# Batch 0 first by halves, later projections inside the first max pass, routing in single steps in the group loop

## The chip, the cores and the metric

One Trainium2 chip, one of its cores. The metric is the device time of one execution in microseconds, as the median of several runs. The profile is one further execution of the same program.

## The reference, cut to what matters

```python
x = L0_attn_x                                   # (4, 1024, 128), fp32
xn = layernorm(x)                               # no scale, no shift, eps 1e-5
q, k, v = heads(xn @ Wq + bq), heads(xn @ Wk + bk), heads(xn @ Wv + bv)   # 16 heads of 8
att = q @ k.T / sqrt(8) + alibi                 # alibi = -slope[h] * (1023 - key)
att = where(causal, att, finfo.min)
a = softmax(att) @ v @ Wo + bo
logits = xn @ Wr                                # 8 experts, top 2, softmax over the two
h = silu(xn @ Wg[e]) * (xn @ Wu[e])             # Wg, Wu: 128 x 512
f = sum over the two experts of weight * (h @ Wd[e]) / sqrt(12)
out = x + a + f
```

## The kernel before, in words

All engines run one program each, ordered by semaphores; nothing is planned by a compiler. The work is 4 batches of 1024 tokens. Attention is cut into 16 groups, each of one batch and four heads. A query-key product is taken in bf16 with q and k split into three bf16 parts each. The parts of a head lie as 72 rows of a stack (`qs`, `ks`), and below them lie rows for the alibi parts, 24 rows of zeros, three rows for the negated maxima and 25 rows that mask the diagonal blocks.

**Prologue** (lines 779 to 905 on VectorE, 1021 to 1060 on TensorE). For each batch in turn VectorE and ScalarE normalise 1024 tokens (`norm`), TensorE transposes them (L1029), takes the routing logits (L1036), the queries and keys (L1044) and the values (L1051). ScalarE copies the transposed tokens (L633) and writes the queries and keys twice, in fp32 and in bf16 (L646). VectorE makes the two lower parts of the queries (L806 to L810), GpSimd those of the keys (L533 to L537). SyncE stores the parts in HBM (L428, eight stores for each batch) and loads them back as stacks (`load`, L412 to L417, seven loads for half a group). Then VectorE alone does the routing arithmetic for all 4096 tokens (L848 to L905): the two best experts, their weights, and with two counting matmuls (L1058, L1059) the slot of each token at its experts. ScalarE issues nine writes that clear the slot table (`slots<-padrow`, L655).

**First max pass.** Group 0's row maxima come first: 38 fills of a PSUM bank by TensorE (`chunk`, L1071), each read by VectorE (`read_chunk`, L919 and L924). Four banks are passed round, so TensorE is at most four fills ahead of VectorE.

**Group loop.** In step i of 38 of group g, TensorE fills a bank with group g + 1's `chunk(g + 1, i)`, then one with group g's `scores(g, i + 3)` (L1100), and at fixed steps come value products (`products`, L1118) and transposes. ScalarE takes exponentials (L687), GpSimd zeroes the upper half of diagonal blocks (L586). The maxima go by a transpose, a negation on ScalarE, four small GpSimd operations (`split_maxima`) and three SyncE transfers each (`place_maxima`, L446) into the stack of the next scores: those of the first half before step 35 of the group ahead, those of the second half before step 8 of the group itself. VectorE ends a group's maxima with `join_maxima` (L929); the stretches of the groups below run from join to join. SyncE's order in group g is `place_maxima(g, 1)`, `place_maxima(g + 1, 0)`, three expert weights in groups 1 to 8 (L453 to L455), `load(g + 2, 0)` and `load(g + 2, 1)`. Chunks of group g + 2 begin with the first step of group g + 1 and wait for that load. GpSimd, after the fourth diagonal block, copies the next group's values (L542) and scatters four token tiles into the slot table (`scatter`, L573 to L577: three copies and one indirect transfer each).

**Behind the loop** come the output projection and 71 tiles of expert work in slots, then the sum of both.

The lines that set the order around the change:

```python
PRODUCTS_AT = (5, 7, 10, 14, 18, 23, 27, 31, 37, 37, 37, 40)
LATE_MAXIMA, EARLY_MAXIMA, LAST_RESULT, FIRST_RESULT = 1, 18, 9, 23
...
if h == 0 and u in (0, 4):
    pe.wait_ge(s_load[g % 2][u // 4], g // 2 * GROUP_LOAD + GROUP_LOAD)
```

Of the kernel before, what the change touches and what calls it, by code (L numbers as in the profile page):

```python
# [14 lines left out]
P = 128  # L15
# [5 lines left out]
HG = 4  # L21
# [9 lines left out]
ROW_ZERO = ROW_ONE + PARTS  # L31
ROW_MAX = 99
# [95 lines left out]

def turns_in_order():
# [6 lines left out]
    for g in range(G):  # L136
        ahead = g + 1 < G
        for i in range(FILLS):
            if ahead:
                turns.append(("chunk", g + 1, i))  # L140
            if i == LATE_MAXIMA:
                turns.append(("maxima", g, 1))
            if i == EARLY_MAXIMA and ahead:
                turns.append(("maxima", g + 1, 0))
# [17 lines left out]
def constants(nc):  # L162
# [19 lines left out]
    fixed_k[ROWS - ROW_ONE:] = np.where(i[None, :] >= edge, huge, 0)  # L182
    before = np.where(i[:, None] < i[None, :], 0x3F80, 0).astype(np.uint16)
# [7 lines left out]
def build(nc, x, Wq, bq, Wk, bk, Wv, bv, Wo, bo, Wr, Wg, Wu, Wd, out):  # L191
# [8 lines left out]
    with ctx:  # L200
# [6 lines left out]
        def sems(name, n=2):  # L207
# [5 lines left out]
        xn = sb("xn", [P, NT * C])  # L213
# [6 lines left out]
        xb = [weights[:, 0:T], weights[:, T:2 * T]]  # L220
        sq = weights[:, 2 * T:3 * T]
        xt = [weights[:, 3 * T:4 * T], weights[:, 4 * T:5 * T]]
        full = [weights[:, 5 * T:6 * T], weights[:, 6 * T:7 * T]]
# [5 lines left out]
                 for a in (weights[:, 9 * T:12 * T], prob_sb[:, 0:3 * T])]  # L229
# [15 lines left out]
        stat = sb("stat", [P, 5, BT])  # L245
# [10 lines left out]
        negated = [rt_all[0:HG * QT, i * P:(i + 1) * P] for i in range(2)]  # L256
        mrest = [rt_all[0:HG * QT, (2 + i) * P:(3 + i) * P] for i in range(2)]
        raw = rt_all[:, 4 * P:4 * P + 2 * HG * QT * (HD + 1)].rearrange("p (f m w) -> p f m w", f=2, w=HD + 1)
# [10 lines left out]
        stage = [sb(f"stage{i}", [P, ROW]) for i in range(2)]  # L269
        stage_idx = [sb(f"stage_idx{i}", [P, 1], u32) for i in range(2)]  # L270
        padrow = sb("padrow", [P, PAD, ROW])

        row_in = [sb(f"row_in{i}", [P, ROW]) for i in range(4)]
        row_t = [sb(f"row_t{i}", [P, P]) for i in range(2)]
# [4 lines left out]
        y_out = [sb(f"y_out{i}", [P, C]) for i in range(2)]  # L279
        y_idx = [sb(f"y_idx{i}", [P, 1], u32) for i in range(4)]  # L280

        xres = vall
        at_sb = [prob_sb[:, i * HALF:(i + 1) * HALF] for i in range(2)]
# [4 lines left out]

        s_const, s_bias, s_fixed, s_ones, s_pad, s_padded, s_iota = [sem("s_" + n) for n in (
            "const", "bias", "fixed", "ones", "pad", "padded", "iota")]  # L290
        s_x, s_rest, s_part2, s_part3, s_split = [sems("s_" + n) for n in ("x", "rest", "part2", "part3", "split")]
# [31 lines left out]

        block = ctx.enter_context(nc.Block())
        CONST = 12 * 16
        GROUP_LOAD = 7 * 16

        def wait_apart(eng, waited, count):

# [942 lines left out]
```

## Time and profile before

| | |
|---|---|
| median of 3 runs | 780.47 us (780.19 to 782.0) |
| the profiled execution's own time | 784.78 us |
| its span, mean granted clock of TensorE | 783.0 us, 0.949 |
| TensorE busy, share of the span | 711.6 us, 91% |
| VectorE | 575.1 us, 73% |
| ScalarE | 455.6 us, 58% |
| GpSimd | 328.5 us, 42% |

How to read it: busy time is the union of the instructions of an engine, and a wait is idle time. PE is the matmul side of TensorE, PEld its weight loads, DVE is VectorE, ACT ScalarE, POOL GpSimd, SP SyncE; SPq are the transfers that SyncE issues. L1071 is line 1071 of the kernel. PEclk is the granted clock as a share of full speed: 1.00 is 2.4 GHz, 0.50 is 1.2 GHz, and a value between is a mean over both. The chain of waits goes back from the last instruction to what released each. A timeline row with x5 merges five like instructions from the first one's start to the last one's end.

### The profile page before, as it was taken

Reading aid. Unit: us, or ns where it says so; the run is one execution under the profiler, and the core shown is the slowest. Engines: PE = TensorE matmul, PEld = TensorE weight load, DVE = VectorE, ACT = ScalarE, POOL = GpSimd, SP = SyncE. Lnnn points to the kernel's source line nnn. Section 1 sums busy time; section 2 is a strip of 40 time slices with the busy share of each in tenths; the row PEclk is TensorE's granted clock in tenths of the full one; section 3 lists DMA queues with packets and bytes.
Section 4 is the critical chain, followed back from the end, with each engine's and each line's share of the span. In section 5 each row is a group of like instructions: output and inputs, shape, how many; then the busy total and the mean of one; then the engine's idle time right before and its main releaser. Section 6 shows DMA issues by size and latency. Waiting matters only on the chain.

```text
span 783.0 us, 17890 instructions
## 1 busy us (share of the span) xinstructions
PE 711.6 (91%) x5681; PEld 442.8 (57%) x5682; DVE 575.1 (73%) x1702; ACT 455.6 (58%) x963; POOL 328.5 (42%) x625
## 2 busy tenths in 40 slices
PE   3974599989999999999999999998899999999980
PEld 2562134444444444434444544443899999999980
DVE  5696998979888988988898888862455555555535
ACT  3532037867777776777777677777544444444430
POOL 2354024654553554355456446546033333333330
PEclk9976569999999999999999999999999999999995
DMA  7779922144224314413211221104011111111118
GB/s 148 178 191 274 198 51 75 47 80 114 70 61 107 92 42 107 113 52 76 70 47 48 64 77 44 43 10 135 1 49 47 47 47 47 47 47 47 47 39 325
DMA packets 75756, 66.66 MB, mean 85 GB/s; under 512 B 17980, under 2 KB 64188, under 8 KB 75692
## 3 DMA queue, kind: packets, MB, share of 16 engines
q1 hardware_dynamic: 60860, 50.04, 25.3%
q10 hardware_dynamic: 10512, 6.89, 4.1%
q0 software_dynamic: 4320, 8.92, 3.2%
q8 instruction: 34, 0.56, 0.3%
q14 instruction: 30, 0.25, 0.1%
HBM read 41.23 MB, written 24.19 MB: 84 GB/s over the span
## 4 chain that ended last, share of the span: by engine, by line
PE 74%; DVE 9%; DMA 6%; issue 3%; POOL 3%; ACT 3%; SPq 1%; POOLq 0%; ACTq 0%; DVEq 0%
PE ps L1225 16%; PE ps L1071 15%; PE ps L1118 15%; PE ps L1100 14%; PE ps L1235 8%; PE ps L1129 2%; DMA ks<-alibi_parts 2%; DMA qs<-mt 2%; DMA vall<-routed 1%; DVE mx L924 1%; POOL prob_sb L586 1%; DVE junk L919 1%; PE ps L1182 1%; ACT prob_sb L687 1%; PE ps L1044 1%
## 5 line engine op out<-in xcount | busy, mean ns | idle before, releaser
L687 ACT ACTIVATE prob_sb<-ps 128x512 f32<-128x512 f32 (+1 forms) x608 | 307.4, 576 | 108.5 <-PE ps L1100 83.1
L919 DVE CUSTOM_DVE_ANT_0 junk<-ps,causal_sb 128x256 bf16<-128x256 f32 (+3 forms) x512 | 218.5, 486 | 42.2 <-PE ps L1071 39.4
L1071 PE MATMUL ps<-ks,qs 99*128 99x512 bf16 (+3 forms) x768 | 233.2, 341 | 11.2 <-DVE mx L919 7.6
L1100 PE MATMUL ps<-qs,ks 127*128 127x128 bf16 (+4 forms) x1152 | 225.9, 275 | 4.3 <-DMA qs<-mt 2.7
L924 DVE TENSOR_REDUCE mx<-ps 128x1 f32<-128x512 f32 x256 | 157.2, 681 | 6.9 <-PE ps L1071 5.7
L586 POOL TENSOR_SCALAR_AFFINE_SELECT prob_sb<-prob_sb 128x512 f32<-128x512 f32 x128 | 79.8, 636 | 189.2 <-ACT prob_sb L687 189.2
L1118 PE MATMUL ps<-prob_sb,vs 128*32 128x512 f32 (+3 forms) x1536 | 156.8, 496 | 0.7 <-POOL prob_sb L586 0.3
L1071 PEld LDWEIGHTS ps<-ks,qs 99*128 99x128 bf16 x768 | 70.8, 99 | 127.3 <-DVE mx L919 37.5
L1100 PEld LDWEIGHTS ps<-qs,ks 102*128 102x128 bf16 (+1 forms) x1152 | 101.6, 98 | 70.2 <-ACT prob_sb L687 11.2
L1225 PE MATMUL ps<-row_t,prob_sb 128*128 128x128 f32 x1136 | 138.4, 275 | 0.9 <-issue 0.9
L1225 PEld LDWEIGHTS ps<-row_t,prob_sb 128*128 128x128 f32 x1136 | 132.5, 192 | 1.1 <-issue 1.1
L605 POOL DMA_INDIRECT routed<-y_out,y_idx x71 | 68.2, 961 | 148.7 <-DVE y_idx L1005 113.2
L994 DVE TENSOR_TENSOR prob_sb<-ps,prob_sb 128x512 f32<-128x512 f32 x71 | 49.1, 692 | 85.3 <-ACT prob_sb L731 43.9
L1235 PE MATMUL ps<-weights,prob_sb 128*128 x568 | 75.3, 275 | 0.1
L577 POOL DMA_INDIRECT slots<-stage,stage_idx x64 | 64.0, 1000 | 17.8 <-POOL stage_idx L575 17.8
L1235 PEld LDWEIGHTS ps<-weights,prob_sb 128*128 128x128 f32 x568 | 69.1, 192 | 0.5 <-issue 0.5
L1118 PEld LDWEIGHTS ps<-prob_sb,vs 128*32 128x32 f32 x1536 | 33.6, 108 | 53.9 <-issue 30.1
L731 ACT ACTIVATE prob_sb<-ps 128x512 f32<-128x512 f32 x71 | 42.3, 597 | 34.9 <-PE ps L1225 34.9
L963 DVE COPY prob_sb<-weights 128x1024 f32 x71 | 49.3, 695 | 18.0 <-issue 17.7
L737 ACT ACTIVATE y_out<-ps,row_in 128x128 f32<-128x128 f32 x71 | 26.1, 368 | 48.3 <-PE ps L1235 48.3
L712 ACT COPY row_t<-ps 128x128 f32<-128x128 f32 x71 | 18.8, 267 | 26.6 <-PE ps L1182 26.6
L1129 PEld LDWEIGHTS ps<-ident,ot 128*128 128x128 f32 x128 | 14.7, 141 | 15.8 <-issue 13.4
(135 smaller groups left out, 529.0 us busy)
## 6 DMA issues: line engine op xcount, KB each, us to landing
qs<-q_split SPq DMA_DIRECT2D x96, 96.0 KB
ks<-k_split SPq DMA_DIRECT2D x96, 96.0 KB
slots<-padrow ACTq DMA_DIRECT2D x9, 520.0 KB, 10.5
row_in<-slots SPq DMA_DIRECT2D x71, 65.0 KB, 1.8
q_split<-weights SPq DMA_DIRECT2D x10, 256.0 KB, 4.9
q_split<-prob_sb SPq DMA_DIRECT2D x10, 256.0 KB, 4.6
weights<-in_L_attn_x SPq DMA_DIRECT2D x4, 512.0 KB, 5.0
weights<-in_L_ffn_Wg SPq DMA_DIRECT2D x8, 256.0 KB, 3.0
```

Source lines behind the costliest of these rows:

```text
L577: pool.indirect_dma_start(slots[:, :], bass.IndirectOffsetOnAxis(ap=stage_idx[r][:, :], axis=0), stage[r][:, :], None).then_inc(s_scatter[ ...
L586: nc.gpsimd.affine_select(out=first, in_=first, compare_op=ALU.is_ge, fill=0.0, base=0, pattern=[[0, HG], [1, P]], channel_multiplier=-1). ...
L605: pool.indirect_dma_start(routed[:, :], bass.IndirectOffsetOnAxis(ap=y_idx[s % 4][:, :], axis=0), y_out[s % 2][:, :], None).then_inc(s_rou ...
L687: nc.scalar.activation(prob[u % PROBS][:, h:h + heads, 0:n], ps[:, score_bank(g, j), 0:heads * n].rearrange("p (c t) -> p c t", c=heads), ...
L919: ins = nc.vector.tensor_tensor_reduce(out=junk[bank][:, k * n:(k + 1) * n], in0=src, in1=causal_sb[:, HALF - n:HALF], scale=1.0, scalar=N ...
L924: ins = nc.vector.tensor_reduce(dst[:, at:at + 1], src, AX.X, ALU.max)
L963: nc.vector.tensor_copy(wgu[s % 2][:, :].rearrange("p (w x) -> p w x", w=2), both[:, :, bass.ds(e * HID, HID)]).then_inc(s_wgu, 1)
L1071: last = nc.tensor.matmul(ps[:, bank_of("chunk", g, i), k * n:(k + 1) * n], qs[g % 2][0:ROW_MAX, qt // QT, h + k, (qt % QT) * P:(qt % QT + ...
L1100: last = nc.tensor.matmul(ps[:, score_bank(g, j), k * n + lo - q0:k * n + hi - q0], ks[g % 2][0:rows, kt // QT, h + k, (kt % QT) * P:(kt % ...
L1118: last = nc.tensor.matmul(ps[32 * h:32 * h + 32, 6, q0:HALF], vs[g % 2][:, kt, h, :], prob[u % PROBS][:, h, 0:HALF - q0],  start=(kt == 0) ...
L1225: last = nc.tensor.matmul(ps[:, 2 * w + s % 2, j * P:(j + 1) * P], wgu[s % 2][:, at:at + P], row_t[s % 2][:, :], start=True, stop=True)
L1235: last = nc.tensor.matmul(ps[:, 6 + s % 2, 0:C], hid[s % 2][:, j * P:(j + 1) * P], wd_sb[:, bass.ds(e * HID + j * C, C)], start=(j == 0), ...
```

## The change

- Batches 0 to 3 have buffers of their own, and the first 1024 tokens come in two transfers. Mean and variance come from `bn_stats` (eight per batch), then small operations; batches 0 and 1 are normalised on VectorE, batches 2 and 3 on ScalarE.
- Batch 0's queries and keys are projected, split (VectorE alone) and stored by halves. Batch 1 follows. Its splits, and those of batches 2 and 3, are all on GpSimd: batch 1's before the loop, batch 2's in group 0, batch 3's in group 1. The stores of batches 2 and 3 are in SyncE's order of groups 0 and 1, ahead of that group's loads.
- Projections of batches 2 and 3 become 18 pieces on TensorE between the fills of the first max pass.
- The routing arithmetic is cut into single operations: one after every fourth `read_chunk` in groups 0 to 4. The counting matmuls are in group 2.
- The nine writes of the slot table go to SyncE, three in group 0 and two each in groups 1 to 3. The expert weights go to groups 4 to 11.
- Scatters start in group 5, six in a group, straight from the token rows (now 130 columns wide) and an index table, with no copies.
- Constants are loaded by ScalarE's queue, the fixed stack rows as whole rows. The 24 zero rows of a stack are gone. The value bias is added by GpSimd in `copy_values`.

The diff, cut to its core:

```diff
-ROW_ZERO = ROW_ONE + PARTS
-ROW_MAX = 99
+ROW_MAX = ROW_ONE + PARTS
+LATE_PIECES = (4, 5, 10, 11, 12, 13, 14, 16, 17, 19, 20, 22, 23, 24, 26, 27, 29, 30)
+COUNT_GROUP, COUNT_AT = 2, 4
+SCATTER_FROM = 5
+SCATTERS = -(-NT * TOPK // (G - SCATTER_FROM))
+PAD_GROUPS = 4
@@ SyncE
+            for hf in range(2):
+                for s in range(2):
+                    sp.wait_ge(s_part3[s], hf + 1)
+                store_split(0, slice(hf * HALF, (hf + 1) * HALF), s_split_first[hf])
+            for hf in range(2):
+                sp.wait_ge(s_split_first[hf], STORED)
+                load(0, hf)
+            for hf in range(2):
+                load(1, hf)
...
+            store_later_split(1)
...
                 place_maxima(g, 1)
                 if g + 1 < G:
                     place_maxima(g + 1, 0)
-                if g == 0:
-                    sp.wait_ge(s_v_ps, B)
-                if 1 <= g <= E:
-                    expert_weights(g - 1)
+                if g + 2 <= B - 1:
+                    store_later_split(g + 2)
...
+                if PAD_GROUPS <= g < PAD_GROUPS + E:
+                    expert_weights(g - PAD_GROUPS)
...
                     load(g + 2, 1)
...
+                for i in range(g, PAD_LOADS, PAD_GROUPS):
+                    if g < PAD_GROUPS:
+                        sp.dma_start(slots[i * PAD * P:(i + 1) * PAD * P, :].rearrange("(j p) c -> p j c", p=P),
+                                     padrow[:, :, :]).then_inc(s_padded, 16)
@@ GpSimd
+            split_later(1, 0)
...
             copy_values(0)
+            split_later(1, 1)
             split_maxima(0, 0)
...
                             copy_values(g + 1)
...
+                        if g + 2 < B:
+                            for s in range(2):
+                                split_later(g + 2, s)
...
+                        if g >= SCATTER_FROM:
+                            at = (g - SCATTER_FROM) * SCATTERS
+                            for k in range(at, min(at + SCATTERS, NT * TOPK)):
+                                scatter(k)
                         if g + 1 < G:
                             split_maxima(g + 1, 0)
@@ ScalarE
+            deviations(0, 0, 1)
...
+            copy_tokens(0)
...
+            deviations(1, 1, 2)
+            for s in range(2):
+                take_first(0, s)
+            copy_logits(0)
+            for s in range(2):
+                take_first(1, s)
+            take_values(0)
+            copy_tokens(1)
+            copy_logits(1)
+            for s in range(2):
+                take_later(1, s)
+            deviations(2, 2, B)
+            take_values(1)
+            for b in range(2, B):
+                normalise(b)
+            nc.scalar.activation(warm[:, 1:2], warm[:, 0:1], ACT.Exp).then_inc(s_warm, 1)
...
+            for b in range(2, B):
+                copy_tokens(b)
+                copy_logits(b)
+                for s in range(2):
+                    take_later(b, s)
+                take_values(b)
+                if b == 2:
+                    negate_maxima(0, 0)
...
+                    act.wait_ge(s_attn, G)
                     copy_row(Count(0))
@@ VectorE
+            for b in range(2):
+                measure(b)
+                scales(b, b, b + 1)
+                normalise(b)
+            for hf in range(2):
+                for s in range(2):
+                    split_first(hf, s)
+            for b in range(2, B):
+                measure(b)
+            scales(2, 2, B)
...
                         read_chunk(g + 1, i)
+                    if i % 4 == 2:
+                        settled()
+                        next(choosing if g < COUNT_GROUP else placing, None)
+                    if (g, i) == (COUNT_GROUP, COUNT_AT):
+                        take_counts()
@@ TensorE
+            for i in range(2):
+                for s in range(2):
+                    project(0, s, i)
+            pe.wait_ge(s_const, CONST)
+            route(0)
...
             for i in range(FILLS):
                 chunk(0, i)
+                if i in LATE_PIECES:
+                    next(pieces)
```

In `scales`, four or five small operations on 8 or 16 columns follow ScalarE's square root, each after the one ahead has ended. `split_later` is three GpSimd operations over 1024 columns (subtract, cast, subtract). `scatter(k)` waits until the scatter two before it has landed.

## Rows read from the trace of the kernel before

**Rows 1.** The page: its first line
```profile
span 783.0 us, 17890 instructions
```
**Rows 2.** Busy time by stage: stretch, its us, PE, PEld, DVE, ACT, POOL, PEclk, DMA, GB/s
```profile
0.00:69.20 69.20, 47.30 (x192) 32.77 (x193) 47.36 (x93) 29.65 (x36) 26.37 (x24) 0.85 0.79 177
...
69.20:86.40 17.20, 2.31 (x6) 0.72 (x6) 15.91 (x41) 0.23 (x1) 4.24 (x4) 0.56 0.93 273
...
86.40:107.00 20.60, 18.65 (x46) 4.25 (x47) 20.60 (x66) 0.27 (x1) 1.40 (x4) 0.50 0.95 165
...
109.20:135.90 26.70, 26.70 (x208) 12.09 (x210) 23.69 (x82) 19.16 (x40) 14.37 (x33) 0.95 0.18 48
...
163.10:192.50 29.40, 27.40 (x230) 12.35 (x226) 24.46 (x83) 20.50 (x45) 14.18 (x33) 1.00 0.38 88
...
192.50:219.70 27.20, 27.20 (x230) 12.48 (x226) 24.21 (x83) 20.53 (x45) 14.12 (x33) 1.00 0.35 82
```
**Rows 3.** The chain of waits, first 150 us: start us, us, what
```profile
13.02 1.96 PE ps L1029 x8
...
107.16 1.28 PE ps L1100 x6
```
**Rows 4.** Groups by line and shape, ACT, first 69 us
```profile
L633 ACT COPY weights<-ps 128x512 f32<-128x512 f32 x8 | 4.4, 600 | 2.1 <-PE ps L1029 2.0
```
**Rows 5.** Timeline, PE in the prologue: start us, us, what
```profile
28.26 1.95 PE L1036 MATMUL ps<-wr_sb,weights 128*128 128x8 f32 x16 [0.73 <-ACT weights L633]
...
40.44 3.59 PE L1036 MATMUL ps<-wr_sb,weights 128*128 128x8 f32 x16 [1.31 <-ACT weights L633]
...
43.88 3.63 PE L1044 MATMUL ps<-weights,wq_sb 128*128 128x512 f32 x4
```
**Rows 6.** Timeline, issues of SP
```profile
42.86 3.09 SPq L428 DMA_DIRECT2D q_split<-prob_sb  x5
...
126.23 0.49 SPq L412 DMA_DIRECT2D qs<-q_split  x1
...
138.60 14.13 SPq L446 DMA_DIRECT2D qs<-mt  x6
```
**Rows 7.** Busy time by stage, three stretches with transfers
```profile
44.00:48.00 4.00, 4.00 (x7) 1.75 (x7) 3.16 (x6) 0.74 (x1) 1.94 (x1) 0.59 0.95 290
...
80.00:102.00 22.00, 13.98 (x31) 2.90 (x31) 21.45 (x66) 0.27 (x1) 1.40 (x4) 0.50 1.20 215
...
128.00:131.00 3.00, 3.00 (x26) 1.29 (x28) 2.63 (x8) 2.25 (x7) 0.64 (x1) 1.00 0.66 159
```
**Rows 8.** Timeline, POOL and DVE between 67 and 77 us
```profile
67.29 2.41 POOL L533 TENSOR_TENSOR weights<-weights,prob_sb 128x1024 f32<-128x1024 f32 x1 [6.75 <-ACT prob_sb L646]
...
69.77 1.22 POOL L535 CAST prob_sb<-weights 128x1024 bf16<-128x1024 f32 x1
...
71.07 2.18 POOL L537 TENSOR_TENSOR prob_sb<-weights,prob_sb 128x1024 bf16<-128x1024 f32 x1
...
71.75 1.53 DVE L853 TENSOR_SCALAR rs<-rs 128x32 f32<-128x32 f32 x1
...
76.18 0.18 DVE L853 TENSOR_SCALAR rs<-rs 128x32 f32<-128x32 f32 x1
```
**Rows 9.** Timeline, POOL in group 1
```profile
142.85 0.40 POOL L542 COPY vs<-vall 128x256 f32<-128x256 f32 x1
```
**Rows 10.** The page, part 6: issues with KB each and us to landing
```profile
slots<-padrow ACTq DMA_DIRECT2D x9, 520.0 KB, 10.5
...
q_split<-prob_sb SPq DMA_DIRECT2D x10, 256.0 KB, 4.6
```
**Rows 11.** The instructions of tile mt
```profile
DMA to landing us min/median/max: 1.6/1.7/6.7
```
**Rows 12.** Timeline, PE in group 2
```profile
171.75 0.39 PE L1100 MATMUL ps<-qs,ks 102*128 102x512 bf16 x1 [0.37 <-DMA qs<-mt]
```
**Rows 13.** The page, part 5
```profile
L577 POOL DMA_INDIRECT slots<-stage,stage_idx x64 | 64.0, 1000 | 17.8 <-POOL stage_idx L575 17.8
```

More of the change, by code:

```diff
@@ L629, in _, with normalise, copy_tokens @@
+            def normalise(b):
+                act.wait_ge(s_shift, 1)
+                for j in range(BT):
+                    n = b * BT + j
+                    last = nc.scalar.activation(xn[:, n, 0:C], xb[b][:, j * C:(j + 1) * C], ACT.Identity,
+                                                bias=stat[6][:, n:n + 1], scale=stat[3][:, n:n + 1])
+                last.then_inc(s_xn, 1)
+            def copy_tokens(b):
                 for i in range(2):
                     act.wait_ge(s_xt_ps, 2 * b + i + 1)
-                    if b >= 2 and i == 0:
-                        act.wait_ge(s_v_ps, b - 1)
@@ L976, in _ @@
             divide(G - 1)
-            for r in range(TOPK):
-                dve.wait_ge(s_scatter[r], 16 * NT)
+            for k in range(2):
+                dve.wait_ge(s_scatter[k], 16 * NT)
             dve.wait_ge(s_xbo, B)
@@ new lines, in value @@
+            def value(b, i):
+                if i == 0 and b == 1:
+                    pe.wait_ge(s_v, 2)
+                if i == 0 and b >= 2:
+                    pe.wait_ge(s_qk, projected(b, 0))
+                for j in range(4):
+                    at = (4 * i + j) * P
+                    last = nc.tensor.matmul(ps[:, banks_of(b, 3)[i], j * P:(j + 1) * P], xt[b % 2][:, at:at + P],
+                                            wv_sb[:, :], start=True, stop=True)
+                last.then_inc(s_v_ps, 1)
@@ new lines, in _ @@
+            pe.wait_ge(s_ident, 16)
+            for i in range(2):
+                transpose_tokens(0, i)
+            pe.wait_ge(s_wqk, 4 * 16)
+            for i in range(2):
+                for s in range(2):
+                    project(0, s, i)
+            pe.wait_ge(s_const, CONST)
+            route(0)
+            for i in range(2):
+                value(0, i)
+            for i in range(2):
+                transpose_tokens(1, i)
+            route(1)
+            for s in range(2):
+                for i in range(2):
+                    project(1, s, i)
@@ new lines, in _, with later_pieces @@
+            for i in range(2):
+                value(1, i)
+            def later_pieces():
+                for b in range(2, B):
+                    for i in range(2):
+                        transpose_tokens(b, i)
+                        yield
+                    route(b)
+                    yield
+                    for s in range(2):
+                        for i in range(2):
+                            project(b, s, i)
+                            yield
+                    for i in range(2):
+                        value(b, i)
+                        yield
```

578 lines of the change are left out of this document (330 added, 248 removed).

## The prediction, made before the change was run

> **What bounds the kernel now.** I read the page's span first, then the busy time by stage, then the chain of waits of the first 110 us, and last the timelines of the queues and engines that the change touches. The median of three runs is 780.47 us; the profiled execution took 784.78 us with a span of 783.0 us [rows 1], so 1.8 us lie outside the span and the whole stands 4.3 us above the median. I work out a difference in this one execution and take it from the median.
>
> By stage, the four batches' projections fill 69.2 us in which no engine is full; the routing arithmetic then fills 17.2 us with DVE alone (15.91 us busy, PE 2.31); the first max pass fills 20.6 us with DVE busy all the time and the granted clock of PE at 0.50, its lower level [rows 2]. In the chain the first transposes start at 13.02 and the first scores of group 0 at 107.16 [rows 3]. Everything ahead of 107.16 is prologue. Behind it stand sixteen groups: PE is busy in all of a 27.2 us group, DVE in 24.21, POOL in 14.12 [rows 2]. One group of 29.4 us has PE busy for 27.40: 2 us of waiting at its start, for a load that stood behind a weight load. So the prologue has room, and the group loop has nearly none on PE, little on DVE, and a queue of transfers that already arrives just in time.
>
> **The prologue, rebuilt.** Batch 0 loses three passes over its 1024 columns on DVE, and PE no longer waits for all constants, but ACT first issues eleven transfers ahead of its first square root. `bn_stats` and 128-column normalising are not in the trace; the start of PE is bounded by 8 (half of the work ahead of 13.02 [rows 3] gone) and 13 (nothing gained). I take 10.5. Then eight transposes 2 us [rows 3], a copy 0.6 [rows 4], four projections of half a batch at 1.8 each (half of 3.63 [rows 5]) to 20.5. ACT takes the first half at once, but `copy_logits(0)` stands in its queue ahead of the second half, and the routing matmuls come after all four projections: 1.95 us at the higher clock, 3.59 at the lower [rows 5], so 22.5 to 24. The halves thus overlap less than they could. Four ACT copies of 0.6 [rows 4] bring 25 to 26.5, three half-length splits on DVE about 28, eight stores at 0.62 each (3.09 for five [rows 6]) 33. A load takes about 5 us from its first issue (126.23 [rows 6]) to the end of its packets near 131 [rows 7]: 38 to 39 for chunk 0 of group 0.
>
> DVE has a second condition: the deviations of batches 2 and 3 come from ACT after the projections of batch 1, near 36, and five small operations follow on DVE while POOL splits batch 1. Of this the trace shows a price: a 32-column `tensor_scalar` took 1.53 us beside POOL's 2.18 us subtraction, and 0.18 alone [rows 8]. The five cost between 1 us and 12 (two splits of 5.8 us each, every operation behind one of POOL's [rows 8]). I take 5: the trace shows the wait for one kind of operation only. The Trainium skill (SBUF — State Buffer, Who interferes with whom) says more: a DVE operation with two SBUF inputs also waits for the whole of a GpSimd operation that reads SBUF. By that rule nearly all five wait, the term is about 8 instead of 5 and the forecast 772. DVE begins its pass at 43, between 39 and 47.
>
> **The pass itself** takes 20.6 us on DVE alone [rows 2]. Between its fills PE now has, for each of two batches, 2 us of transposes, routing, 3.6 to 7.3 us of projections and about as much of values as of routing [rows 3, 5]. A batch is a chain across PE and ACT: copy, route, project, four ACT copies of 0.6 [rows 4], value into the same bank. I count 13 us a batch, with PE lower in the clock at the start and higher once it is full; ahead of it 5 us until ACT has normalised batches 2 and 3, loaded its table and copied, behind it 4 us of remaining fills: 34 or 35 us, so the first scores at about 77. Bounds: DVE alone gives 64; PE at 0.50 throughout gives 18.65 for the fills [rows 2] and 33 for the pieces, 52 us, so 95. **Gain at 107.16: 30 us** (12 to 43). The routing arithmetic's 17.2 us are inside it.
>
> **What the group loop gives back.** *Stores.* In group 0 POOL starts two splits about 7 us after the join (142.85 against 135.9 [rows 9, 2]); at 5.8 us each [rows 8] and with the maxima's parts it ends near +20. SP has `place_maxima(1, 0)` in front, then eight stores (5 us of issue), then `load(2, 0)`. Eight stores of 256 KB [rows 10] at 290 GB/s [rows 7] are 7 us, the load's packets 3 more [rows 7]: landing at +31, wanted at +26.7. PE waits there in order, with everything behind it: **4.5 us** (2 to 7). Group 1 has the same store, but is already stretched by the next item and hides it.
>
> *Pads.* Three writes of 520 KB [rows 10] now follow `load(2, 1)` on SP, and two in each of groups 1 to 3. They moved 215 GB/s in the trace [rows 7]: 2.5 us each. Behind them in the same queue stands `place_maxima(g + 1, 1)`, whose first issue came 2.7 us after the join (138.60 [rows 6]) and whose rows usually land in 1.7 us and once took 6.7 [rows 11]. I read the queue as one line, as the late load of the 29.4 us group shows [rows 2]. The scores of the second half want them 6 us into a group and already waited 0.37 us (171.75 [rows 12], in the group whose start lost 2 us). With three pads they land about 11 us into group 1: 5 us lost. With two behind a load that ends 2 us into the group: 2 + 5 + 1.7 = 8.7, and with less in the queue ahead 8: 2 us in each of three groups. **11 us** (0 if the small rows pass the pads, 15 if the queue is slower). This is the likeliest loss, because DMA rows rather than engine slack set it.
>
> *Routing steps.* About 41 operations of 0.39 us (15.91 us [rows 2]), nine a group in groups 0, 2 and 3: 3.5 us, which takes DVE from 24.2 to 27.7 in a 27.2 us group. Groups 0 and 1 wait for transfers meanwhile; groups 2 to 4 lose about 1 us each: **3 us** (0 to 9; at the upper end every step starves PE, and those beside POOL's splits wait as in [rows 8]).
>
> *Smaller edits.* The two counting matmuls move into group 2: 0.8 us on PE. Six scatters instead of four a group, without their three copies: 6 us of issue at 1.0 [rows 13] against 4 and copies, between a gain and 2 us, hidden by POOL's 13 idle us [rows 2]; without that cover the causal selects would be late. Weights move from groups 1 to 8 to groups 4 to 11, with the same late loads: nothing. The bias in `copy_values`, the wait on `s_attn` before `copy_row` and the 24 zero rows less in a stack: nothing, as PE streams the same columns, POOL idles, and DVE divides before ACT gets there. In the last group POOL is free some us earlier but ACT ends it: 0 to 1 gained, 0.5 taken.
>
> **Sum:** -30 + 4.5 + 11 + 3 + 0.8 - 0.5 = -11.2 us, 773.6 for the profiled execution, 769 against the median. A measurement of this kernel can tell about 0.3%, 2.3 us, from no change.
>
> **Rivals.** *The queue keeps up* (chance 0.25): the small rows pass the pads, the store costs 2. Then -30 + 2 + 3 + 0.3, 756 us. For it: a load and three weight transfers cost only 2 us [rows 2]. Against it: three weight transfers are under half of the bytes that now stand in line, and a landing of 6.7 us occurred [rows 11]. *The pass hides the pieces* (0.12): scores at 67, a gain of 40, losses of 18.8 as forecast, 759 us. It needs PE at its higher level from the first piece on; against it, 0.50 over the whole old pass [rows 2]. *The clock stays low* (0.13): every fill and piece of the first max pass runs at 1.2 GHz, scores at 93, a gain of 14, losses 18.8: 785 us, slower than before. Its point: it decides if the pass lasts over 45 us from 43, since then the gain is under the losses. For it: PE was busy for 18.65 of 20.6 us and yet at 0.50; against it: it was at 0.95 in group 0 [rows 2], once it had work back to back. *The change does not do what it says* in one place, the halves: that is in the sum already.
>
> **Numbers.** The forecast has 0.50. From the cases: 0.85 faster by over 0.3%, 0.06 within, 0.09 slower. The range runs from 750 (gain of 36 with losses of 6) to 783, and leaves out the fastest rival's far end and most of the low clock's case.
>
> **What would show it.** Right: first scores near 77; a PE wait of 3 to 6 us on a load at the start of group 1; PE waits on the maxima's rows in groups 1 to 4; groups from 5 on at 27 to 28 us. Wrong: groups 0 to 4 at 27 us each (the queue keeps up), DVE without gaps in the pass (pieces hidden), or PE at 0.50 until after 90 (the clock). A wait of POOL's causal selects from group 5 on would show the scatters mispriced.

## The result, and the profile after

The changed kernel takes **833.99 us** (median of four runs, 825.5 to 842.1) against 780.97 us for the kernel before on the same chip: a ratio of 1.064, 95% interval 1.056 to 1.073. I had forecast 769 and a gain. The profiled execution took 836.04 us, span 834.0, so this part compares it with the profiled execution of before, span 783.0 [rows 1]. Executions of one kernel differ among themselves by up to 27 us where it has long stalls (run 5 below) and by 4 us where its stalls are short (run 8), the longer ones at a lower mean clock; a ratio is given only where the runs settle one.

Between the two spans lie 51 us. I call the stretch between two joinings of maxima a group, group 0 beginning at the first. The first joining stands at 113.1 (before 109.2), the last at 572.6 (before 523.1), and behind it 261.4 us follow (before 259.9). So 3.9 us are lost ahead of the loop, where I had put a gain of 30; 45.6 us in the loop, where I had put a loss of 18.8; 1.5 us behind it.

**Ahead of the loop.** The page's first rows, TensorE's busy time and granted clock in 40 slices:

```profile
span 834.0 us, 17876 instructions
...
PE 722.1 (87%) x5681; PEld 445.9 (53%) x5682; DVE 559.4 (67%) x1710; ACT 467.3 (56%) x1003; POOL 303.2 (36%) x441
...
PEclk9956899789997997999999799999999999999995
```

The timeline of ACT and its queue in the first 30 us (start, us, what):

```profile
4.05 0.33 ACTq L671 DMA_DIRECT2D qs<-fixed_q  x1
4.41 9.68 ACTq L671 DMA_DIRECT2D ks<-fixed_k  x1
14.12 10.28 ACTq L674 DMA_DIRECT2D wo_sb<-in_L_attn_Wo  x1
24.43 2.32 ACTq L674 DMA_DIRECT2D bo_row<-in_L_attn_bo  x1
26.78 1.28 ACT L676 ACT_TABLE_LOAD   x1 [26.78 <-issue]
```

The fourth transfer of fixed stack rows keeps ACT for 9.7 us and the next one for 10.3; only then does ACT load the table for the square root that DVE and PE wait for. SP is held as well: its last three loads of x take 29.7 us to issue (6.5 in run 1 below). The timeline of PE, its first matmul and its next long wait:

```profile
31.82 1.94 PE L1201 MATMUL ps<-ident,xn_all 128*128 128x128 f32 x8 [31.82 <-DVE xn_all L931]
...
51.35 2.94 PE L1209 MATMUL ps<-wr_sb,weights 128*128 128x8 f32 x13 [10.90 <-DMA bo_row<-in_L_attn_bo]
```

Before, PE began at 13.02 [rows 3]. The second wait is for a constant that stands in the queue behind the fixed rows. Busy time by stretch (columns as in [rows 2]) shows what the transfers do meanwhile, and then five groups of the loop and the inside of one:

```profile
14.00:24.00 10.00, 0.00 (x0) 0.00 (x0) 0.00 (x0) 0.00 (x0) 0.00 (x0) 1.00 0.06 26
...
113.10:141.00 27.90, 26.67 (x208) 11.01 (x208) 27.65 (x90) 19.50 (x42) 19.51 (x23) 1.00 0.23 71
141.00:184.90 43.90, 33.36 (x218) 13.93 (x222) 29.58 (x89) 20.96 (x43) 19.37 (x23) 0.81 0.57 133
184.90:218.90 34.00, 30.13 (x241) 13.30 (x234) 27.30 (x98) 21.60 (x48) 8.55 (x17) 0.95 0.35 80
...
281.40:308.60 27.20, 27.20 (x230) 12.42 (x226) 24.29 (x84) 20.52 (x45) 14.48 (x23) 1.00 0.31 74
308.60:343.80 35.20, 31.77 (x234) 13.97 (x230) 24.66 (x84) 21.45 (x45) 14.30 (x23) 0.85 0.39 79
...
309.30:312.70 3.40, 0.01 (x1) 0.02 (x2) 0.00 (x0) 0.53 (x2) 0.00 (x0) 0.92 0.85 126
312.70:316.00 3.30, 3.30 (x19) 1.48 (x20) 2.10 (x6) 1.72 (x4) 1.29 (x3) 0.50 0.37 63
316.00:319.00 3.00, 3.00 (x18) 1.46 (x19) 1.74 (x6) 2.16 (x4) 1.37 (x4) 0.50 0.02 4
319.00:322.00 3.00, 3.00 (x22) 1.27 (x18) 1.11 (x4) 0.77 (x2) 0.31 (x1) 0.50 0.00 0
322.00:325.00 3.00, 3.00 (x31) 1.50 (x23) 1.82 (x13) 1.94 (x5) 2.66 (x4) 0.94 0.00 0
```

From 14 to 24 us no engine works, and of the 16 DMA engines 0.06, one sixteenth, is busy, at 26 GB/s.

**In the loop.** The last five rows are what I had no term for. At 309.3 PE is idle for 3.4 us, waiting for keys; then it is busy without a gap, but at 0.50, its lower level of 1.2 GHz, until about 322. The group is 8.0 us longer than its neighbour, and 3.4 of them are the wait. In the kernel before a wait of 1.6 us stood in the same place of a group, and the clock stayed at 1.00 [rows 2]. Transfers under way do not account for the lower clock: from 316 to 322 the DMA engines are busy for 0.02 and 0.00 of the time, and it is still 0.50. What PE waited for in the loop (total us, times, longest):

```profile
PE ps L1284 <- DMA ks<-alibi_parts: 16.3, 6, 7.5
PE ps L1313 <- DMA qs<-mt: 8.1, 6, 3.0
PE ps L1295 <- DVE mx L1085: 2.6, 2, 2.1
```

With two groups of 0.9 and 0.8 not shown it waits 28.7 us; by the same view of the kernel before 5.0. That is 23.7 more. The loop is 45.6 longer, so some 22 us are not waiting: PE is busy for 431.2 us in it, before for 408.6. Most of that is the lower clock, with a little of added work. SP's timeline around the worst place, the change from group 0 to group 1:

```profile
133.44 3.23 SPq L429 DMA_DIRECT2D q_split<-weights  x5
136.71 2.47 SPq L429 DMA_DIRECT2D k_split<-weights  x3
139.22 0.55 SPq L439 DMA_DIRECT2D qs<-q_split  x1
...
146.38 4.80 SPq L506 DMA_DIRECT2D slots<-padrow  x3
151.22 3.47 SPq L471 DMA_DIRECT2D qs<-mt  x3
```

The store of batch 2 stands ahead of the load that PE wants at 140.8, and three pads ahead of the maxima's rows.

### The profile page after: what moved, and what is told of

Same layout as the page of the kernel before. It is cut to its first block, busy times and chain, and to the rows that moved or that the text cites. A ratio compares the mean times of both kernels' runs of the same rounds, so it can differ in the third digit from the quotient of the medians.

```text
span 834.0 us, 17876 instructions
## 1 busy us (share of the span) xinstructions
PE 722.1 (87%) x5681; PEld 445.9 (53%) x5682; DVE 559.4 (67%) x1710; ACT 467.3 (56%) x1003; POOL 303.2 (36%) x441
## 4 chain that ended last, share of the span: by engine, by line
PE 62%; DMA 13%; POOL 5%; issue 4%; ACT 4%; DVE 4%; SPq 4%; ACTq 3%; POOLq 0%; DVEq 0%
PE ps L1453 15%; PE ps L1284 11%; PE ps L1331 11%; PE ps L1313 10%; PE ps L1463 8%; DMA ks<-alibi_parts 4%; DMA bo_row<-in_L_attn_bo 3%; DMA qs<-mt 3%; PE ps L1342 2%; POOL prob_sb L629 2%; DVE mx L1085 2%; ACT prob_sb L795 2%; PE ps L1224 1%; DMA vall<-routed 1%; ACTq L671 1%
## 5 line engine op out<-in xcount | busy, mean ns | idle before, releaser
L1284 PE MATMUL ps<-ks,qs 75*128 75x512 bf16 (+3 forms) x768 | 233.7, 342 | 24.2 <-DMA ks<-alibi_parts 19.0
L1313 PE MATMUL ps<-qs,ks 103*128 103x128 bf16 (+4 forms) x1152 | 232.7, 282 | 9.8 <-DMA qs<-mt 8.4
L1284 PEld LDWEIGHTS ps<-ks,qs 75*128 75x128 bf16 x768 | 72.5, 101 | 141.8 <-DVE mx L1085 31.9
L1313 PEld LDWEIGHTS ps<-qs,ks 78*128 78x128 bf16 (+1 forms) x1152 | 103.9, 101 | 79.4 <-ACT prob_sb L795 11.5
L1453 PE MATMUL ps<-row_out_all,prob_sb 128*128 128x128 f32 x1136 | 138.4, 275 | 0.9 <-issue 0.9
L1453 PEld LDWEIGHTS ps<-row_out_all,prob_sb 128*128 128x128 f32 x1136 | 132.5, 192 | 1.1 <-issue 1.1
L657 POOL DMA_INDIRECT routed<-row_out_all,y_idx x71 | 68.0, 958 | 150.4 <-DVE y_idx L1175 109.5
L620 POOL DMA_INDIRECT slots<-xn_all,slot_of x64 | 62.5, 977 | 25.4 <-DMA slots<-xn_all,slot_of 17.8
L1133 DVE COPY prob_sb<-weights 128x1024 f32 x71 | 49.3, 694 | 18.4 <-issue 18.1
L848 ACT ACTIVATE row_out_all<-ps,row_in_all 128x128 f32<-128x128 f32 x71 | 26.1, 367 | 49.9 <-PE ps L1463 49.9
L1201 PE MATMUL ps<-ident,xn_all 128*128 128x128 f32 x32 | 7.0, 375 | 33.9 <-DVE xn_all L931 31.8
L822 ACT COPY row_out_all<-ps 128x128 f32<-128x128 f32 x71 | 18.8, 266 | 26.8 <-PE ps L1410 26.8
```

What stands on the lines that cost most here:

```text
L620: pool.indirect_dma_start(slots[:, :], bass.IndirectOffsetOnAxis(ap=slot_of[:, n, r:r + 1], axis=0), xn[:, n, :], None).then_inc(s_scatter ...
L657: pool.indirect_dma_start(routed[:, :], bass.IndirectOffsetOnAxis(ap=y_idx[s % 4][:, :], axis=0), y_out[s % 2][:, :], None).then_inc(s_rou ...
L1133: nc.vector.tensor_copy(wgu[s % 2][:, :].rearrange("p (w x) -> p w x", w=2), both[:, :, bass.ds(e * HID, HID)]).then_inc(s_wgu, 1)
L1284: last = nc.tensor.matmul(ps[:, bank_of("chunk", g, i), k * n:(k + 1) * n], qs[g % 2][0:ROW_MAX, qt // QT, h + k, (qt % QT) * P:(qt % QT + ...
L1313: last = nc.tensor.matmul(ps[:, score_bank(g, j), k * n + lo - q0:k * n + hi - q0], ks[g % 2][0:rows, kt // QT, h + k, (kt % QT) * P:(kt % ...
L1453: last = nc.tensor.matmul(ps[:, 2 * w + s % 2, j * P:(j + 1) * P], wgu[s % 2][:, at:at + P], row_t[s % 2][:, :], start=True, stop=True)
```

## The experiments

My theory after this reading had four parts: **A**, a transfer of 31 rows runs on one DMA engine and holds whatever stands behind it on both queues; **C, D, E**, in the loop stores make loads late, pads make maxima's rows late, and six scatters in a row make the next maxima late; and every such stall is paid twice, in waiting and in the clock behind it. The rivals: **B**, ACT simply issues too much ahead of its first work; and DVE's steps of routing, or the bytes themselves, slow the loop wherever they stand.

**1. The fixed rows cut in two.**

```diff
-                    act.dma_start(stacks[par][ROW_ONE:ROWS_DIAG, ...], fixed)
+                    for lo, hi in ((0, 16), (16, ROWS_DIAG - ROW_ONE)):
+                        act.dma_start(stacks[par][ROW_ONE + lo:ROW_ONE + hi, ...], fixed[lo:hi])
```

> The changed kernel with each of its four fixed transfers of 31 rows cut into two, of 16 and of 15 rows; same bytes, same queue (ACT's), 15 transfers on it instead of 11. Theory A (a transfer of 31 rows goes through one DMA engine, at some 25 GB/s, and holds what stands behind it): ACT's wo_sb and bo_row issue within 3 us instead of 12.6, the table load starts near 9 instead of 26.8, PE's first matmul at 12 to 15 instead of 31.8, the first scores at 76 to 82 instead of 109, and the time falls by about 32, to 802 (796 to 810). Rival B (it is the number or the bytes of the transfers that ACT issues ahead of its first activation): PE's start stays at 31 or goes to 35, and the time stays at 830 or above. Either way the loop stays slow: groups 1, 2, 4, 6 and 11 of the loop at 33 to 44 us each, since nothing of it is changed.

Measured: 826.7 us (813.9 to 833.3; before 785.2 on this chip). The timeline of PE and the busy time by stretch:

```profile
14.65 1.94 PE L1202 MATMUL ps<-ident,xn_all 128*128 128x128 f32 x8 [14.65 <-DVE xn_all L932]
```
```profile
14.00:20.00 6.00, 4.59 (x11) 2.75 (x12) 5.29 (x28) 1.84 (x4) 0.00 (x0) 1.00 1.10 193
...
151.70:194.90 43.20, 38.40 (x236) 15.44 (x232) 28.02 (x97) 22.13 (x46) 8.72 (x17) 0.72 0.30 65
```

The same bytes from the same queue, in more transfers: the engines' mean share is 1.10, PE starts 17 us earlier, the first scores come at 80.4 instead of 110.7. B has fallen as the cause of these 17 us. The Trainium skill (DMA: Bandwidth & Descriptors, Why a DMA increments its semaphore by 16 and not by 1) says that a transfer uses as many engines as the largest number up to 16 that divides the slowest dimension of both its sides: 31 gives one, 16 and 15 give 16 and 15, and by it the 55 rows of before had 11. The trace agrees for 31, with 0.06 busy; for 16 and 15 it shows a share of 1.10 but not how many engines each transfer had, and for 55 no row here shows the number. The time fell by much less than the 30 us of the prologue: PE waits 29.7 us in the loop, nearly as before, but the loop is 478 us instead of 459, with groups 2 and 3 at a clock of 0.72 and 0.74. My expectation took the loop to stay as it was, so its 802 us was wrong; why the clock stays low for longer here at nearly the same waits is not shown.

**2. The fixed rows left whole, but issued by SP behind the loads of x.**

```diff
-                    act.dma_start(stacks[par][ROW_ONE:ROWS_DIAG, ...], fixed)
+                    sp.dma_start(stacks[par][ROW_ONE:ROWS_DIAG, ...], fixed)
```

> The changed kernel with the four fixed transfers of 31 rows left whole, but issued by SP behind the loads of x instead of by ACT. Theory A (one DMA engine for a transfer of 31 rows, whoever issues it): ACT is free by 7 and PE starts at 12 to 15, but the 1 MB still takes that engine 40 us, SP is held at it, and batch 0's stores and loads, which SP issues behind it, come late: the first scores between 85 and 105 and the time between 808 and 830. Rival B (ACT's queue is what was held, by the number of its transfers): all is cured, the first scores at 76 to 82 and the time at 802.

Measured: 823.2 us, ratio 1.048 (1.044 to 1.052). PE begins at 10.74; first scores 92.3. SP's timeline:

```profile
13.21 7.47 SPq L426 DMA_DIRECT2D ks<-fixed_k  x1
21.62 18.11 SPq L434 DMA_DIRECT2D q_split<-weights  x5
```

Five half-batch stores that took 3.2 us to issue in run 1 take 18.1 here. The wait has moved with the transfers, as A says.

**3 to 5. One edit of the loop at a time, each on top of run 1.** In run 3 the stores go behind the loads of their group; in run 4 the pads go behind `place_maxima(g, 1)`, where SP waits some 14 us for the next maxima; in run 5 two of the six scatters go behind the last mask of the group.

```diff
@@ run 3
-                if g + 2 <= B - 1:
-                    store_later_split(g + 2)
...
                     load(g + 2, 1)
+                if g + 2 <= B - 1:
+                    store_later_split(g + 2)
@@ run 4
                 place_maxima(g, 1)
+                for i in range(g, PAD_LOADS, PAD_GROUPS):
+                    if g < PAD_GROUPS:
+                        sp.dma_start(slots[...], padrow[:, :, :])
...
                     load(g + 2, 1)
-                for i in range(g, PAD_LOADS, PAD_GROUPS):
...
@@ run 5
-                            for k in range(at, min(at + SCATTERS, NT * TOPK)):
+                            for k in range(at, min(at + 4, NT * TOPK)):
                                 scatter(k)
...
+                    if u == UNITS - 1 and g >= SCATTER_FROM:
+                        for k in range(at + 4, min(at + SCATTERS, NT * TOPK)):
+                            scatter(k)
```

> On top of the 16- and 15-row kernel (824 in its profiled run, loop of 478 us between the first and the last joining of maxima): in groups 0 and 1 SP issues the store of batch g+2 behind the two loads of group g+2 instead of ahead of them. Theory C (the stores ahead of the loads make the loads late): the stall of 4.9 us for the keys of group 2 goes, and group 1, now 41 us long at a clock of 0.83, loses the part of it that the low clock made; the stalls for the maxima rows, 2.2 and 3.5 us in groups 1 and 2, stay or grow by 1 to 2, as the store now stands ahead of those rows. Time 808 to 820. If the stores are not what makes the load late, 4.9 stays and the time with it, 820 to 830.

> On top of the 16- and 15-row kernel: the pads of groups 0 to 3 are issued by SP behind the second-half maxima rows of the group, where SP then waits some 14 us, instead of behind the loads, ahead of the next group's rows. Theory D (the pads ahead of the maxima rows cause the four stalls of groups 1 to 4 that end on those rows, 2.2, 3.5, 2.1 and 1.9 us, and each of them the fall of the clock behind it): these four fall to under 0.7 each, groups 2, 3 and 4 from 43, 40 and 33 us to 27 to 32 each, the 4.9 us for the keys of group 2 stays, and the time falls by 25 to 35, to 789 to 800. Rival (the steps of routing that DVE takes in groups 0 to 4 slow these groups, and the stalls are theirs): the stalls and the time stay, 818 to 830.

> On top of the 16- and 15-row kernel: of the six scatters of a group from 5 on, four stay ahead of the splitting of the next group's maxima and two go behind the last mask of the group. Theory E (six scatters end 2.6 us behind the maxima that POOL should split, and so SP's maxima rows, weights and loads are that much later): the stalls for keys at groups 6, 7 and 11 (2.4, 2.4 and 3.7 us, with 1.8 at 12) fall to 1.6 or less, the clock stays at full speed in these groups, they take 27 to 29 us each instead of 33, 31 and 36, and the time falls by 12 to 16, to 808 to 814. Rival (the expert weights that SP issues ahead of the load make it late, as they did in the kernel before by 1.6 us in one group): no change, 820 to 830.

Run 3: 819.5 and 835.7 us, not told apart from run 1. In the one execution profiled, the longer one, no stall for keys is left in group 1; but what PE waits for is now

```profile
PE ps L1314 <- DMA qs<-mt: 28.0, 6, 13.0
```

13.0 us at once, where I had expected the 2.2 to grow by 1 or 2: the maxima's rows stand behind both the store and the pads, 2.0 and 1.6 MB. The edit moved the stall, and in this execution made it longer.

Run 4: 793.5 us, ratio 1.010 (1.006 to 1.015): 33 us less than run 1 by the medians, and 18 between the slowest of its five runs and the fastest of run 1's four, as D said. Waits, and groups 2 to 4:

```profile
PE ps L1285 <- DMA ks<-alibi_parts: 16.1, 7, 5.8
...
PE ps L1314 <- DMA qs<-mt: 2.1, 4, 0.7
```
```profile
155.60:185.80 30.20, 28.43 (x240) 12.60 (x232) 27.24 (x95) 21.34 (x47) 8.56 (x17) 1.00 0.41 86
185.80:214.70 28.90, 27.81 (x232) 12.43 (x229) 26.90 (x95) 20.91 (x46) 8.88 (x17) 1.00 0.35 82
214.70:242.30 27.60, 26.73 (x218) 12.16 (x220) 26.29 (x91) 19.82 (x43) 8.37 (x17) 1.00 0.31 70
```

The waits for the maxima's rows fall from 10.4 us to 2.1, and these three groups from 116 us (43.2, 39.7, 33.3) to 87: 29 us, though PE waits in them only 5 us less (8.8 and 3.7). The stall for the keys of group 2 stayed, at 5.8. DVE's steps are all still there, so they were not what cost these 29 us.

Run 5: 798.0 and 824.7 us, too far apart for a verdict. In its profile, of the longer one, the stalls at groups 6, 7, 11 and 12 are 1.6, 1.0, 1.8 and 0.4 us (run 1: 2.4, 2.4, 3.7, 1.8); groups 6 and 11 still lost clock (0.89), which I had not expected.

**6 to 8. The edits together.** Run 6 joins the edits of runs 1 and 3 to 5. Run 7 puts everything large into SP's waiting place: stores in groups 1 and 2, pads in 0, 3 and 4, weights too; run 8 is run 7 with the halved fixed rows on SP.

```diff
                 place_maxima(g, 1)
+                if g in (1, 2):
+                    store_later_split(g + 1)
+                if g in PAD_AT:
...
+                if PAD_GROUPS <= g < PAD_GROUPS + E:
+                    expert_weights(g - PAD_GROUPS)
                 if g + 1 < G:
                     place_maxima(g + 1, 0)
```

> The three edits together on the 16- and 15-row kernel: stores behind the loads, pads behind the second-half maxima rows, scatters four and two. If stalls by SP's order and the falls of the clock behind them are the whole of the loop's loss, the loop comes to 418 to 430 us against 478 (before: 414), and with the first scores at 82 the time is 764 to 776, faster than the kernel before on the same chip by 1 to 2.5%. If DVE's steps of routing or the added work of the prologue cost the loop time of their own, groups 1 to 4 stay at 30 or more without a stall that ends on a DMA, and the time is 785 to 800.

> The 16- and 15-row kernel with scatters four and two, and with everything big that SP issues in the loop (the stores of batches 2 and 3, now in groups 1 and 2; the nine pads, three each in groups 0, 3 and 4; the expert weights) standing right behind the second-half maxima rows of a group, where SP waits some 14 us, and nothing between the loads and those rows. If a late transfer is the cause of every stall in the loop, and a stall of over 2 us the cause of every fall of the clock, the stalls left are those of the kernel before (up to 1.6 us), no group runs under a clock of 0.95, the loop is 414 to 422 us, and the time 757 to 766. If the stores or the weights cost the same wherever they stand (their bytes, not their place), groups 1, 2 or 11 keep a stall of 2 us or more and the time is 770 to 785.

> The same, with the eight fixed transfers of 16 and 15 rows issued by SP behind the loads of x instead of by ACT. PE's first matmul at 10.7 instead of 14.6, as with the whole transfers on SP; SP is free again by 17, ahead of the first store at 21. First scores 3 to 4 us earlier than in the kernel with them on ACT, and the time 3 to 4 us lower, 753 to 763; nothing gained, if the stores then wait for the fixed rows on the way.

Run 6: 777.1 us, ratio 0.987 (0.983 to 0.991), a little above the 776 I had allowed; its profile, of a longer execution (788.8), keeps stalls of 3.6 and 3.4 us behind the stores. Run 7: 766.9 us, ratio 0.976 (0.973 to 0.980), just above the 766 I had allowed. Run 8: 763.4 us, **ratio 0.971 (0.968 to 0.975)**, 3.5 us under run 7 on the same chip: so much ACT's issuing of the fixed rows still cost (PE starts at 10.70 instead of 13.56). Place decides, not bytes: run 7 moves the bytes that run 6 moves, and no wait for a transfer in its loop is over 0.8 us. The timeline of PE in run 8:

```profile
10.70 1.94 PE L1207 MATMUL ps<-ident,xn_all 128*128 128x128 f32 x8 [10.70 <-DVE xn_all L937]
...
38.90 1.55 PE L1290 MATMUL ps<-ks,qs 75*128 75x512 bf16 x4 [3.94 <-DMA ks<-alibi_parts]
...
76.80 0.83 PE L1319 MATMUL ps<-qs,ks 103*128 103x128 bf16 x6
```

One long group is left in runs 7 and 8, which I had not expected: group 1, by stretch in run 8,

```profile
107.10:140.20 33.10, 31.43 (x218) 13.02 (x220) 29.53 (x89) 20.41 (x43) 19.66 (x23) 0.85 0.33 99
```

where PE waits 1.2 us for a read of DVE at 119 and runs at 0.50 behind it.

**9. One stall put back.** Run 7 with three pads behind the loads of group 3 again.

```diff
-                if g in PAD_AT:
+                if g in PAD_AT and g != 3:
...
                     load(g + 2, 1)
+                if g == 3:
+                    for i in range(PAD_AT.index(g), PAD_LOADS, len(PAD_AT)):
+                        sp.dma_start(slots[...], padrow[:, :, :])
```

> The first of these kernels with three of its nine pads put back behind the loads of group 3, as the change has them: one stall, of 2 to 3.5 us, on the maxima rows of group 4, and no other edit. If a stall costs only its length (the rule of my prediction), the time rises by 2 to 4. If the clock falls behind it as it did behind the stalls of the changed kernel (to a mean of 0.70 to 0.85 over a group), group 4 becomes 33 to 40 us long instead of 28, with PE busy nearly all of it, and the time rises by 7 to 13.

Measured: 781.0 us, ratio 0.990 (0.986 to 0.994), 14 us over run 7. SP's timeline, then the busy time around the stall:

```profile
202.74 2.46 SPq L510 DMA_DIRECT2D slots<-padrow  x3
205.24 4.08 SPq L472 DMA_DIRECT2D qs<-mt  x3
```
```profile
209.00:215.00 6.00, 0.15 (x1) 0.13 (x2) 0.72 (x4) 0.00 (x0) 1.03 (x2) 0.84 1.29 179
215.00:222.00 7.00, 7.00 (x29) 3.03 (x27) 4.42 (x16) 3.52 (x7) 0.00 (x0) 0.50 1.25 170
222.00:229.00 7.00, 7.00 (x28) 1.71 (x27) 4.88 (x10) 3.86 (x8) 1.26 (x4) 0.50 0.29 86
229.00:242.80 13.80, 13.80 (x110) 6.33 (x112) 11.83 (x41) 8.63 (x18) 2.76 (x5) 0.96 0.27 70
```

PE's one wait is 5.9 us, longer than I had expected, and behind it come 14 us at 0.50 with PE busy throughout. The group takes 39.7 us against 27.6 in run 7 (where it waits 0.9): 12.1 us, of which 5.0 are waiting and about 7 the clock. The one stall, priced by its length alone, is priced at under half here.

**10 to 12. The last long group.** Three edits of run 8: the splits of batches 2 and 3 spread over four groups (with the stores, pads and weights moved to fit, which the cut diff leaves out); no routing step in group 1 (the rest a group later, so seven scatters to a group from 6 on); the steps of group 1 late in it.

```diff
@@ run 10
-                        if g + 2 < B:
-                            for s in range(2):
-                                split_later(g + 2, s)
+                        if g < 2 * (B - 2):
+                            split_later(2 + g // 2, g % 2)
@@ run 11
-COUNT_GROUP, COUNT_AT = 2, 4
-SCATTER_FROM = 5
+COUNT_GROUP, COUNT_AT = 3, 4
+SCATTER_FROM = 6
...
-                    if i % 4 == 2:
+                    if i % 4 == 2 and g != 1:
@@ run 12
-                    if i % 4 == 2:
+                    if (i >= 20 and i % 3 == 2 if g == 1 else i % 4 == 2):
```

> The fastest kernel so far (763; batch 2 and 3 split by POOL in groups 0 and 1, both operands in one group) with one operand to a group, in groups 0 to 3; the stores of batches 2 and 3 go to groups 2 and 4, the pads to 0, 1 and 3, the weights one group later. Open is what makes the last long group, group 1 at 33.1 us, where PE waits 1.2 us for a read of DVE at 119 and the clock is 0.5 behind it. If it is POOL's splitting beside DVE (one 32-column step of DVE took 0.99 us beside it), half of it per group takes the stall under 0.7 and the group to 27.2 to 28.5, and the time is 756 to 760. If DVE's steps of routing are too much for the long fills whatever POOL does, group 1 stays at 32 to 34 and the time at 762 to 765.

> The same kernel at 763 with no step of routing in group 1: the choice is made in groups 0 and 2, the count in group 3, the scatters start in group 6 (seven to a group, four and three). If the steps of DVE are what makes PE wait in group 1, the wait goes though POOL still splits both operands there, the group takes 27.2 to 28 us at full clock, and the time is 756 to 760, unless a stall of the same kind comes up in group 2 or 3. If POOL's splitting slows DVE's reads themselves, the stall of 1.2 and the 33 us stay, with the time at 762 to 765.

> The kernel at 763 with the five steps of the choice that DVE takes in group 1 put behind its turn 20 (at turns 20, 23, 26, 29 and 32), where POOL no longer splits batch 3, instead of at turns 2 to 18. If it is a step beside POOL's long splits, among the long fills, that makes PE wait, the stall of 1.2 us and the low clock behind it go, group 1 takes 27.2 to 28 us, and the time is 756 to 759, 3.3% under the kernel before on the same chip. If steps of this kind make PE wait wherever they stand in a group, a stall of about 1 us comes up later in group 1, and the time stays at 761 to 765.

Run 10, spread splits: 761.8 us, ratio 0.972 (0.966 to 0.978), group 1 still 32.6 us. Run 11, no steps: group 1 is

```profile
107.20:134.20 27.00, 26.57 (x222) 12.13 (x224) 25.03 (x84) 19.84 (x43) 18.91 (x23) 1.00 0.41 121
```

at full clock, although POOL splits there as before (18.91 us busy). So POOL's splits alone do not make PE wait in this group; the wait needs DVE's steps. The time is 772.5 all the same (I had allowed 756 to 760), and what PE waits for from 247 us on names the price of a seventh scatter:

```profile
PE ps L1337 <- POOL prob_sb L635: 9.5, 15, 1.9
```

POOL's causal masks are late. Run 12, late steps: 760.5 us, **ratio 0.968 (0.964 to 0.972)**, the lowest of all, but not told apart from run 8 (0.968 to 0.975). A wait of 1.2 us came up again, at 127; the clock stayed at 1.00 and the group took 29.8 us. But turn 20 was not late enough to be clear of POOL. The timelines of POOL and DVE in run 12, then the same step in group 2 of run 11, where POOL splits nothing:

```profile
125.01 2.13 POOL L582 TENSOR_TENSOR attn<-weights,attn 128x1024 bf16<-128x1024 f32 x1
...
125.15 2.27 DVE L986 SCALAR_TENSOR_TENSOR rt_all<-rt_all,eidx 128x256 f32<-128x256 f32 x1
```
```profile
136.99 0.42 DVE L986 SCALAR_TENSOR_TENSOR rt_all<-rt_all,eidx 128x256 f32<-128x256 f32 x1
```

The step takes 2.27 us beside the split and 0.42 without it, and DVE's read behind it is what PE waits for. In run 8 the two steps ahead of the wait at 119 also stand beside splits and take 0.99 and 1.24 us (0.18 and 0.41 in group 2 of run 11), and run 10 keeps the same two beside its one split in group 1, at 0.99 and 1.24. In run 11 the same steps without splits, in group 2, leave waits for DVE of at most 0.4 us at full clock, and so do splits without steps, in group 1. So what makes PE wait here is a step beside a split, and runs 10 and 12 did not part the two. In group 0 of run 8 the same meeting leaves only 0.4 us; why it costs less there is not shown.

## Why the prediction was wrong

- **The step that failed first** is the start of PE in "The prologue, rebuilt": "ACT first issues eleven transfers ahead of its first square root" stood there without a price, and PE's start was bounded by 8 and 13. It was 31.8. I looked at how many transfers there were and not at their shape: the change turned 55 rows of broadcast pieces into 31 whole rows, and 31 is prime. Runs 1 and 2 show it. Of the 62 us between the 773.6 of the forecast and the profiled 836.0, 34 lie ahead of the loop and 27 in it.
- **The rest of the prologue was right.** With the shape mended alone PE starts at 14.65 in run 1 and at 13.56 in run 7, above my bound of 13: the issues on ACT had a price of 3 to 4 us of their own. With the fixed rows off ACT's queue as well (run 8) PE starts at 10.70 (10.5), chunk 0 of group 0 at 38.90 (38 to 39), the first scores come at 76.80 (77), a gain of 30 on 107.16 [rows 3]. The halves, the pieces between the fills and the bounds on `bn_stats` held.
- **DVE's five small operations beside POOL**: I took 5 us, the Trainium skill's rule (SBUF — State Buffer, Who interferes with whom) made it 8. DVE spent 5.7 us between 70.69 and 76.43, on six operations and not five. The timelines of POOL and DVE in the changed kernel:

```profile
71.57 2.14 POOL L576 TENSOR_TENSOR attn<-weights,attn 128x1024 bf16<-128x1024 f32 x1
...
74.36 2.11 POOL L572 TENSOR_TENSOR weights<-weights,attn 128x1024 f32<-128x1024 f32 x1
```
```profile
71.76 1.98 DVE L922 TENSOR_SCALAR prob_sb<-prob_sb 128x16 f32<-128x16 f32 x1
...
74.46 2.04 DVE L959 SCALAR_TENSOR_TENSOR prob_sb<-prob_sb 128x16 f32<-128x16 f32 x1
```

  Both end when POOL's operation ends, at 73.7 and 76.5. The first is the kind of [rows 8]; the second has two inputs in SBUF, the kind that the rule adds, so the trace agrees with the rule. My size was nearer, as the other four took 0.2 to 0.7 us; run 8 spends 5.5 us on the same six.
- **The second step that failed is the price of the loop's stalls: they were found, but priced by their length.** Stores 4.5: 5.0 in run 1 and 7.5 in the changed kernel, on the load I had named. Pads 11: the waits for maxima's rows come to 10.4 in run 1 (2.2, 3.5, 2.1 and 1.9 in groups 1 to 4, where I had 5, 2, 2 and 2) and 8.1 in the changed kernel, on the queue and the rows I had named. Run 4 shows what such waits cost: 29 us for 5, and run 9 12.1 for 5.0. I had [rows 2] with the granted clock beside a group that waited 1.6 us and kept 1.00, and concluded that a wait costs only itself. "The clock stays low" was a rival for the first max pass only.
- **Weights, "with the same late loads: nothing"**, and **scatters, "between a gain and 2 us, hidden by POOL's 13 idle us"**: keys came 1.6 to 3.4 us late in groups 6, 10 and 11. Six scatters end at 298.2, 2.7 us after ACT had the next maxima at 295.5, and the weights stand ahead of the load behind them. Run 6, with the scatters moved and the weights not, keeps a wait of 1.7 us in group 11, at a mean clock of 0.89; run 7, with both moved, has none. So the place of the weights counts; whether the scatters had to move as well is not shown. The cover that I named is real: at seven scatters the masks are late.
- **Routing steps, 3 (0 to 9), and counting, 0.8.** In run 8, where no wait for a transfer is over 1.0 us, groups 0 to 4 take 146.7 us, 10.7 over five of 27.2: nearly three times my sum. Of it 5.9 lie in group 1, where PE is busy some 4 us longer at a mean clock of 0.85. The upper end of my range named what happens there, steps that wait beside POOL's splits.
- **The rivals.** "The queue keeps up" is out: the small rows do not pass the pads. What came, a wait on a transfer in the prologue and a clock that falls in the loop, was none of them, so the 0.09 for slower came from the wrong mechanism.

## What to carry to other kernels

Look at a transfer's shape before its place: 31 rows in one transfer kept one DMA engine busy, the same rows as 16 and 15 were spread over them (a mean share of 1.10), and the slow transfer also held what was issued behind it, on the other queue too. Put large transfers on a queue at the place where it would wait anyway, never between a load and the small rows that the next matmul wants. Price a stall of TensorE not by its length alone: look at the granted clock behind it. And keep VectorE's small steps clear of GpSimd's long operations where TensorE waits for VectorE.

## What I had not expected of the hardware

- Transfers that crowd on one DMA engine hold the engines that issue behind them. The first three of the 31-row transfers took 0.25 to 0.54 us to issue; the fourth took 9.68 us of ACT, the next transfer, of another shape, 10.28, and three loads 29.7 us of SP, against 0.4 to 0.5 us for an ordinary issue.
- A stall of 3.4 us was followed by some 9 us at 1.2 GHz with PE busy all the time, one of 5.9 us by 14. Length alone does not decide: 1.2 us at 119 in run 8 was followed by 0.50, 1.2 us at 127 in the last run and 1.6 us in the kernel before were not. What does decide was not settled by these runs.
